# Four graph attention layers in one launch: ELU's residual sum, slope of the first layer's rows, entry waits and step order

**Profile.** One profiled execution on the slowest core, in us unless ns is written; L12 is line 12 of the kernel. 1 busy time (PEld: TensorE's weight loads), 2 busy tenths in 40 slices (PEclk: granted clock), 3 DMA queues, 4 the chain that ended last, 5 costly groups with the idle time before them and its releaser, 6 DMA issues. The chain is left out here.

```text
span 335.0 us, 7451 instructions; the slowest of 8 cores (333.3 to 335.0 us)
## 1 busy us (share of the span) xinstructions
PE 296.8 (89%) x2652; PEld 223.2 (67%) x2652; DVE 256.5 (77%) x621; ACT 223.5 (67%) x527; POOL 76.9 (23%) x128
## 2 busy tenths in 40 slices
PE   0789977899999997999877899999977899999993
PEld 0658745666687676789645667579854576687773
DVE  2459884598898898998795498998959748887734
ACT  1147724499897688869685078765875949978821
POOL 2110311250000105537831010634864000000000
PEclk9999999799999999999999999999997999999998
DMA  6990003526350073000000430044000071800101
GB/s 135 287 298 2 2 1 64 125 45 146 66 124 3 1 166 87 0 3 4 4 2 0 108 81 0 3 95 97 2 2 0 0 164 36 182 2 31 34 2 63
DMA packets 14954, 20.68 MB, mean 62 GB/s; under 512 B 2371, under 2 KB 7750, under 8 KB 14918
## 3 DMA queue, kind: packets, MB, share of 16 engines
q1 hardware_dynamic: 14918, 20.20, 25.3%
HBM read 6.56 MB, written 1.05 MB: 23 GB/s over the span
## 5 line engine op out<-in xcount | busy, mean ns | idle before, releaser
L797 DVE CUSTOM_DVE_ANT_0 probs<-pscore,mask 128x512 f32<-128x512 f32 x128 | 84.2, 685 | 21.6 <-issue 18.5
L668 ACT ACTIVATE probs<-probs,shift 128x512 f32<-128x512 f32 x128 | 91.6, 718 | 12.2 <-DVE shift L797 12.0
L1039 PE MATMUL ptrans<-ident,probs 128*128 128x128 f32 x544 | 79.1, 276 | 7.7 <-ACT probs_t L677 4.7
L1039 PEld LDWEIGHTS ptrans<-ident,probs 128*128 128x128 f32 x544 | 62.6, 141 | 27.6 <-issue 11.9
L1032 PE MATMUL pscore<-stack 96*128 96x512 f32 x128 | 57.0, 485 | 5.1 <-DVE shift L797 2.9
L677 ACT ACTIVATE probs_t<-ptrans 128x512 f32<-128x512 f32 x82 | 47.4, 592 | 8.8 <-PE ptrans L1039 8.1
L1065 PE MATMUL pout<-probs_t,val 128*32 128x256 f32 x512 | 32.0, 392 | 1.3 <-ACT val L602 1.3
L402 DVE COPY probs_t<-ptrans 128x512 f32<-128x512 f32 x46 | 31.0, 684 | 2.7 <-PE ptrans L1039 2.6
L1032 PEld LDWEIGHTS pscore<-stack 96*128 96x128 f32 x128 | 22.8, 191 | 12.5 <-DVE shift L797 4.8
L1135 PE MATMUL ptrans<-part,edges 128*128 128x66 bf16 x768 | 25.7, 193 | 0.1
L1135 PEld LDWEIGHTS ptrans<-part,edges 128*128 128x128 bf16 x768 | 24.4, 97 | 1.9 <-issue 1.5
(11 more groups left out here) (136 smaller groups left out, 491.9 us busy)
## 6 DMA issues: line engine op xcount, KB each, us to landing
stack<-split SPq DMA_DIRECT2D x96, 128.0 KB, 2.4
probs_t<-in_adj SPq DMA_DIRECT2D x2, 1024.0 KB, 9.8
x<-in_x SPq DMA_DIRECT2D x8, 128.0 KB, 4.9
result<-hn SPq DMA_DIRECT2D x4, 256.0 KB, 2.2
w_v<-in_wv SPq DMA_DIRECT2D x2, 256.0 KB, 7.6
w_qk<-in_wg SPq DMA_DIRECT2D x1, 512.0 KB, 4.0
ot<-in_w0t SPq DMA_DIRECT2D x1, 256.0 KB, 3.1
w_s<-in_w SPq DMA_DIRECT2D x1, 256.0 KB, 5.6
```

What stands on the lines that cost most here:

```text
L668: sc.activation(buf[:, :], buf[:, :], ACT.Exp, scale=-1.0, bias=shift[g][:, step[2]:step[2] + 1], accum_out=sums[g][:, b, t, head:head + 1 ...
L797: vec.tensor_tensor_reduce(out=probs[turn(step, SCORES) % RING][:, :], in0=pscore[turn(step, SCORE_BANKS) % 3][:, :], in1=mask[g][:, t, :] ...
L1039: last = nc.tensor.transpose(dst[:, P * c:P * c + P], src[:, P * c:P * c + P], ident[:, :])
```

**Starting point.**

| | us |
|---|---|
| time, median of 3 runs (range) | 337.83 (337.01 to 339.35) |
| the profiled execution: its time / span of its slowest core | 336.75 / 335.0 |
| spans of the eight cores | 333.3 to 335.0 |
| busy TensorE / VectorE / ScalarE / GpSimd | 296.8 / 256.5 / 223.5 / 76.9 |
| TensorE idle before its first matmul, waiting for VectorE's normalised rows | 9.8 |
| TensorE idle for normalised rows over the whole span | 12.3 |

**Computes.**

```python
h = jnp.maximum(_layernorm(x, axis=-1), 0.0)
x = x + L0(h)   # hidden = h @ w; e = leaky_relu(s1 + s2.T, 0.1) masked; softmax(e) @ hidden; elu
h = jnp.maximum(_layernorm(x, axis=-1), 0.0)
x = x + L1(h)   # 8 heads of 32: softmax(q k.T / sqrt(32), masked) v; relu(...) @ Wo
h = jnp.maximum(_layernorm(x, axis=-1), 0.0)
x = x + L2(h)   # 8 heads: softmax(leaky_relu(s_i + s_j, 0.2), masked) @ h; elu
h = jnp.maximum(_layernorm(x, axis=-1), 0.0)
x = x + L3(h)   # 8 heads as L1, then gate = sigmoid([c, x] @ Wg.T + bg); gate * x + (1 - gate) * c
```

**Patch.** ELU no longer uses GpSimd: behind the minimum VectorE adds max(z, 0) to x, and once ScalarE has the exponential it adds exp - 1 to x. For three of the eight rows of tiles of layer 0 (LEAKS: graph 0 tiles 0 and 1, graph 1 tile 0) ScalarE adds s1 and applies the slope in one `Prelu` activation in place of two VectorE passes. `norm` signals each tile, the first `ht` waits tile by tile, and products on `ht` wait chunk by chunk (`vp` and `rows` as `v0` and `qk` below). TABLE is new (w0 stands first), as are MOVERS, EDGES and every DELAY, which now has an entry for GpSimd too.

```diff
 TABLE = """
-ht:0.0 stats:0 norm:0 ht:0.1 w0:0 v0:0.0 v0:0.1 mask:0 v0:0.2 v0:0.3 stats:1 s2:0 ht:1.0 norm:1 e:0.0 ht:1.1 v0:1.0
-v0:1.1 mask:1 v0:1.2 e:0.1 v0:1.3 e:0.2 tr:0.0 tr:0.1 e:0.3 s2:1 pv0:0.0 tr:0.2 e:1.0 pv0:0.1 e:1.1 tr:0.3 elu:0.0
-pv0:0.2 pv0:0.3 tr:1.0 e:1.2 elu:0.1 elu2:0.0 tr:1.1 elu2:0.1 pv0:1.0 stats:2 tr:1.2 pv0:1.1 pv0:1.2 ht:2.0 ht:2.1
...
+w0:0 ht:0.0 ht:0.1 v0:0.0 v0:0.1 v0:0.2 v0:0.3 stats:0 mask:0 s2:0 ht:1.0 ht:1.1 norm:0 stats:1 lk:0.0 v0:1.0 norm:1
+v0:1.1 e:0.0 lk:0.1 e:0.1 v0:1.2 mask:1 v0:1.3 tr:0.0 e:0.2 tr:0.1 s2:1 pv0:0.0 e:0.3 tr:0.2 pv0:0.1 lk:1.0 tr:0.3
+e:1.0 elu:0.0 e:1.1 pv0:0.2 pv0:0.3 elu2:0.0 tr:1.0 e:1.2 elu:0.1 elu2:0.1 stats:2 tr:1.1 pv0:1.0 tr:1.2 ad:0 norm:2
+pv0:1.1 pv0:1.2 ht:2.0 ht:2.1 qk:2.0.0 e:1.3 qk:2.0.1 vp:2.0 lk:1.1 maskt:0.0 elu:1.0 tr:1.3 elu2:1.0 pv0:1.3
+elu:1.1 sc:2.0 elu2:1.1 stats:3 vp:2.1 sc:2.1 tr:2.0 sc:2.2 wa:0 qk:2.1.0 sc:2.3 sc:2.4 tr:2.1 sc:2.5 tr:2.2
...
+sc:7.28 tr:7.22 pv:7.1 no:7.0 sc:7.29 tr:7.23 tr:7.24 tr:7.25 sc:7.30 pv:7.2 sc:7.31 tr:7.26 tr:7.27 ri:7.1 tr:7.28
+tr:7.29 ga:7.0 tr:7.30 pv:7.3 tr:7.31 cn:7.0 ga:7.1 rb:7.1 no:7.1 cn:7.1 gate:7.0 gate:7.1
 """
...
 MOVERS = {
     0: "aaaa",
-    1: "aadd",
-    2: "aaddaadaadadadddaadaaaddaddaaada",
-    3: "daaaadadaaadddddaadaaaaaaaadaada",
-    6: "adaadddadadaadaadaaaaaaadaaaaada",
-    7: "aaaddaaadadaddaaaadaaaaaadddaada",
+    1: "aaad",
+    2: "aadaadaaadaadadaddaadadadaadaaaa",
+    3: "adaaaaaaaaaadaaaaadaaaaaaaaaaddd",
+    6: "aaaadaaaaaaddaaaaaaaaaaaadaaaddd",
+    7: "adaddadaadaaddaaaadaaddaaaddddda",
 }
-EDGES = {4: "daddaada", 5: "ddddaada"}
+EDGES = {4: "dadddada", 5: "ddaddada"}
+
+LEAKS = {0: "aadd", 1: "addd"}
...
-    "e": {"scores_moved": "dve", "probs_ready": "act"},
+    "e": {"scores_moved": "dve", "probs_ready": "act"}, "lk": {},
...
-    "elu": {"elu_min": "dve", "elu_exp": "act"}, "elu2": {"elu_ready": "dve", "xsum_ready": "pool"},
+    "elu": {"elu_min": "dve", "relu_ready": "dve", "elu_exp": "act"}, "elu2": {"xsum_ready": "dve"},
...
+def leaks(step):
+    return LEAKS[step[1]][step[2]] == "a"
...
+def portion(event, step, k, n):
+    return n * (COUNT[event, step] - 1) + k + 1
...
-                if kind == "elu2":
-                    j = step[2]
-                    half = slice(2 * j, 2 * j + 2)
-                    pool.wait_ge(S["elu_ready"], done("elu_ready", step))
-                    gp.tensor_tensor(x[g][:, half, :], z[g][:, half, :], x[g][:, half, :], ALU.add)\
-                        .then_inc(S["xsum_ready"], 1)
...
+                if kind == "lk" and leaks(step):
+                    t = step[2]
+                    score = ("e",) + step[1:]
+                    buf = probs[turn(score, SCORES) % RING]
+                    act.wait_ge(S["scores_moved"], done("scores_moved", score))
+                    sc.activation(buf[:, :], buf[:, :], ACT.Prelu, bias=val[g][:, t, D:D + 1], alpha=SLOPE0)\
+                        .then_inc(S["leaky_ready"], 1)
                 if kind == "e":
                     t = step[2]
                     buf = probs[turn(step, SCORES) % RING]
-                    act.wait_ge(S["scores_moved"], done("scores_moved", step))
+                    if leaks(step):
+                        act.wait_ge(S["leaky_ready"], done("leaky_ready", ("lk",) + step[1:]))
+                    else:
+                        act.wait_ge(S["scores_moved"], done("scores_moved", step))
                     sc.activation(buf[:, :], buf[:, :], ACT.Exp, bias=small[g][:, 4 + t:5 + t],
                                   accum_out=small[g][:, 8 + t:9 + t]).then_inc(S["probs_ready"], 1)
...
                 if kind == "norm":
                     dve.wait_ge(S["rstd_ready"], done("rstd_ready", ("stats", v)))
                     for t in range(NT):
-                        ins = vec.tensor_scalar(hn[g][:, t, :], x[g][:, t, :], mv[g][:, t, 0:1], rstd[g][:, t:t + 1],
-                                                op0=ALU.subtract, op1=ALU.mult)
-                    ins.then_inc(S["normed"], 1)
+                        vec.tensor_scalar(hn[g][:, t, :], x[g][:, t, :], mv[g][:, t, 0:1], rstd[g][:, t:t + 1],
+                                          op0=ALU.subtract, op1=ALU.mult).then_inc(S["normed"], 1)
...
                     s1 = val[g][:, t, D:D + 1]
-                    vec.scalar_tensor_tensor(out=sm[:, t:t + 1], in0=sm[:, t:t + 1], scalar=-1.0,
-                                             in1=s1, op0=ALU.mult, op1=ALU.subtract)
-                    vec.tensor_scalar(buf[:, :], buf[:, :], s1, None, op0=ALU.add).then_inc(link_dve, 1)
+                    ins = vec.scalar_tensor_tensor(out=sm[:, t:t + 1], in0=sm[:, t:t + 1], scalar=-1.0,
+                                                   in1=s1, op0=ALU.mult, op1=ALU.subtract)
+                    if not leaks(step):
+                        ins = vec.tensor_scalar(buf[:, :], buf[:, :], s1, None, op0=ALU.add)
+                    ins.then_inc(link_dve, 1)
                     dve.wait_ge(link_dve, w.next_link())
-                    vec.scalar_tensor_tensor(out=sm[:, 4 + t:5 + t], in0=sm[:, t:t + 1], scalar=SLOPE0,
-                                             in1=sm[:, t:t + 1], op0=ALU.mult, op1=ALU.min)
-                    vec.scalar_tensor_tensor(out=buf[:, :], in0=buf[:, :], scalar=SLOPE0, in1=buf[:, :],
-                                             op0=ALU.mult, op1=ALU.max).then_inc(S["scores_moved"], 1)
+                    ins = vec.scalar_tensor_tensor(out=sm[:, 4 + t:5 + t], in0=sm[:, t:t + 1], scalar=SLOPE0,
+                                                   in1=sm[:, t:t + 1], op0=ALU.mult, op1=ALU.min)
+                    if not leaks(step):
+                        ins = vec.scalar_tensor_tensor(out=buf[:, :], in0=buf[:, :], scalar=SLOPE0, in1=buf[:, :],
+                                                       op0=ALU.mult, op1=ALU.max)
+                    ins.then_inc(S["scores_moved"], 1)
...
                     vec.tensor_scalar(ez[g][:, half, :], z[g][:, half, :], 0.0, None, op0=ALU.min)\
                         .then_inc(S["elu_min"], 1)
+                    vec.scalar_tensor_tensor(out=x[g][:, half, :], in0=z[g][:, half, :], scalar=0.0,
+                                             in1=x[g][:, half, :], op0=ALU.max, op1=ALU.add).then_inc(S["relu_ready"], 1)
                 if kind == "elu2":
                     half = slice(2 * step[2], 2 * step[2] + 2)
                     dve.wait_ge(S["elu_exp"], done("elu_exp", ("elu",) + step[1:]))
-                    vec.scalar_tensor_tensor(out=z[g][:, half, :], in0=ez[g][:, half, :], scalar=-1.0,
-                                             in1=z[g][:, half, :], op0=ALU.add, op1=ALU.max)\
-                        .then_inc(S["elu_ready"], 1)
+                    dve.wait_ge(S["relu_ready"], done("relu_ready", ("elu",) + step[1:]))
+                    vec.scalar_tensor_tensor(out=x[g][:, half, :], in0=ez[g][:, half, :], scalar=-1.0,
+                                             in1=x[g][:, half, :], op0=ALU.add, op1=ALU.add)\
+                        .then_inc(S["xsum_ready"], 1)
...
                 if kind == "ht":
                     j = step[2]
-                    pe.wait_ge(S["normed"], done("normed", ("norm", v)))
                     for t in range(NT):
+                        if j == 0:
+
+                            pe.wait_ge(S["normed"], portion("normed", ("norm", v), t, NT))
                         last = nc.tensor.transpose(bank[:, P * t:P * t + P], hn[g][:, t, P * j:P * j + P], ident[:, :])
                     last.then_inc(S["ht_made"], 1)
                     if L > 0 and j == 1:
 
                         pe.wait_ge(w_loaded[L], 16 * W_LOADS[L])
-                if kind in ("v0", "vp", "rows", "qk"):
-                    pe.wait_ge(S["ht_ready"], done("ht_ready", ("ht", v, 1)))
                 if kind == "v0":
                     t = step[2]
                     pe.wait_ge(w0_loaded, 16)
                     pe.wait_ge(S["w0_ready"], done("w0_ready", ("w0", 0)))
                     for c in range(DC):
+                        pe.wait_ge(S["ht_ready"], done("ht_ready", ("ht", v, c)))
                         last = mm(bank[:, 0:D + 2], hts[:, c, P * t:P * t + P], w0_s[:, c, :],
                                   start=c == 0, stop=c == DC - 1)
...
                     for c in range(DC):
+                        pe.wait_ge(S["ht_ready"], done("ht_ready", ("ht", v, c)))
                         last = mm(bank[:, :], wp[:, c, P * b:P * b + P], hts[:, c, :], start=c == 0, stop=c == DC - 1)
                     last.then_inc(S["qk_made"], 1)
...
```

More of the change, by code:

```diff
@@ L64 @@
 TABLE = """
-ht:0.0 stats:0 norm:0 ht:0.1 w0:0 v0:0.0 v0:0.1 mask:0 v0:0.2 v0:0.3 stats:1 s2:0 ht:1.0 norm:1 e:0.0 ht:1.1 v0:1.0
-v0:1.1 mask:1 v0:1.2 e:0.1 v0:1.3 e:0.2 tr:0.0 tr:0.1 e:0.3 s2:1 pv0:0.0 tr:0.2 e:1.0 pv0:0.1 e:1.1 tr:0.3 elu:0.0
-pv0:0.2 pv0:0.3 tr:1.0 e:1.2 elu:0.1 elu2:0.0 tr:1.1 elu2:0.1 pv0:1.0 stats:2 tr:1.2 pv0:1.1 pv0:1.2 ht:2.0 ht:2.1
```

(41 more changed lines are left out.)

**After the run.** Change in run time: -4.0%.

The changed kernel takes 325.2 us against 337.9 us before: ratio 0.960, 95% interval 0.9575 to 0.963. One of its four executions took 342.3 us, with the cores of one die at a granted clock of 0.90 to 0.96, and is left out of the ratio.

A forecast was written before the change was run, and what follows sets the result against it. TensorE was taken to bound the kernel, 296.8 of 335.0 us busy. 337.83 less 2.6 for the start and 1.3 for layer entries gave 333.9 us, range 330.5 to 337.5.

The forecast's parts named there:

- start 2.6: Before the first value matmuls: w0 and tile-wise transposes let them begin at 10.9, not 13.80; 2.9 us earlier, 2.6 kept.
- layer entries 1.3: Chain into the normalisation: VectorE addition for GpSimd's and tile-wise waits shorten it by 1 us or more; TensorE gains 1.3.
- that evens out: VectorE gains 8 passes of 0.69, loses three first-layer rows and eight moves, which ScalarE takes on; no net term.
- a few short waits: Part of the slower case: the new order loses a few short waits too, given no size of their own.
- slack: VectorE (256.5 us busy) and ScalarE (223.5) were said to have slack except near layer entries.
- three terms, 9.7, 0.5 and 0.6: At the start: last normalised tile about 9.7, remaining transposes half a microsecond, ScalarE's copy 0.6; first value matmul at 10.9.
- the predicted passes: In ELU: GpSimd's addition of 1.27 us becomes a VectorE one of 0.69; VectorE gains 8 passes of 0.69.
- the forecast's way to 342 us: First layer: each of three Prelu rows reloads ScalarE's table twice at 1.28 us, plus lost short waits; slower: 0.08.

**Why the prediction was wrong.**

The kernel became 12.6 us faster (337.9 to 325.2 us, ratio 0.960), where 3.9 were predicted. The direction was right and the size was not.

**The step that failed** is the one that gave the new schedule no term of its own. The sum was start 2.6, layer entries 1.3, and "that evens out" for the moves between ScalarE and VectorE. The new order of steps appeared only as a thing that might lose "a few short waits". Measured, the schedule is the largest term, but only beside the new code. New code with the old step order, delays and engine assignments took 333.8 us; old code with the new ones 337.9; both together 325.2. So the schedule is worth 0 with the old code and 8.6 us with the new. That the new code with the old schedule took almost exactly the forecast 333.9 us is luck: it gained nothing at the start, where 2.6 were forecast, and its 3.6 us all came between the first scores of the second graph and the input of visit 3 (74.63 for 77.99 us), where the layer entries of the whole kernel had been given 1.3.

**The main cause** is the fit of the assignments and the order to the shortened chains. Every engine here works through a fixed list. A step handed to an engine that is busy with something else at that place holds up TensorE, although on average VectorE is busy for 78% and ScalarE for 70% of the span; the forecast read such averages as slack. Putting back only the two tables that say which of them empties a PSUM bank or makes a head's edges brought the changed kernel from 325.2 to 338.9 us, and the three letters in which the tables of edges differ did 6.4 of it alone (331.7 us). The very tables that are worth 13.6 us there slowed the old kernel, timed beside it at 337.6, to 349.1 us. How much of the fit lies in the order and how much in the delays stays open, as these two were always changed together. Whether the passes even out (46 to 39 moves) was the wrong question; what counts is where each stands.

**The reasoning on layer entries** took TensorE's waits for normalised rows behind the start, 2.5 us (12.3 less 9.8), as the most that shorter entries could return, and gave them 1.3. This is too little even in the old order: there the code changes gave 3.6 us, and 2.5 of it was there on the median core at the first entry behind ELU (43.8 for 46.3 us). The likely reading, which no run isolates, is that a schedule made for a late arrival puts other work ahead of it and pays elsewhere, so that its trace does not show the price as a wait for the normalisation. In the new schedule the price is in the open: with waits for the whole normalised input and both transposed chunks in place of tile-wise and chunk-wise ones the kernel took 331.9 us (6.7 more), with ELU's sum back on GpSimd 328.6 (3.4 more). Not all of the first is waiting: TensorE idled 3.9 us more and was busy 2.4 us longer, at a mean granted clock of 0.976 for 0.982.

**The start** was forecast 2.9 us earlier, of which 2.6 kept. The value matmuls began at 12.05 for 13.80, 1.75 us earlier: w0's small matmuls, now first, waited until 8.48 for their operand's load and held back the transpositions. The forecast has no term for that load, which took 4.0 us from its issue at 3.13 in the kernel before and 5.2 from 3.14 here. (Its own three terms, 9.7, 0.5 and 0.6, make 10.8 and not 10.9.) By the first scores of the second graph the median core was 2.3 us ahead (25.7 for 28.0 us), close to what was forecast. On the slowest core, which sets the time, nothing was left of it (27.94 for 27.96), as its clock had fallen; core 4, at full clock throughout, came there at 25.24 for its 28.02 before.

**ELU** took the predicted passes (8 of 683 ns and 8 of 685). VectorE was to stay level and fell from 256.5 to 251.9 us busy. The forecast's own terms do not even out: 8 passes of 0.69 gained, 3 rows of 1.17 and 8 moves of 0.69 lost leave 3.5 us less. Not in them were one head more of edges (1.5 us more by the rows) and the 2.5 us by which GpSimd's sum had held up VectorE (last section).

**The slopes** on ScalarE neither reload a table (one load of 1283 ns as before) nor help: without them the kernel took 324.4 us. So the forecast's way to 342 us, two reloads for each of the three rows, did not come about.

**What to carry to other kernels.**

In a statically ordered kernel near its bound, the order, the delays and the engine of each copy are one object with the durations of the steps: do not price a new schedule at zero because its passes seem to even out, and do not judge a shorter step in the old schedule alone (3.6 us there, 12.6 with the schedule made anew). Nor is an assignment carried over from another order harmless: here the same table was worth 13.6 us in one kernel and cost 11.4 in the other. When an operation is moved to an engine's idle time, look first at when its operands land.

**What the runs showed of the hardware.**

A VectorE operation with two operands in SBUF that starts during a GpSimd addition of two SBUF operands is held up by it, and the profile shows the wait as busy time. Timeline of the kernel before (L891 is VectorE's pass of `elu2`, L548 GpSimd's):

```profile
252.16 0.69 DVE L891 SCALAR_TENSOR_TENSOR hn<-ez,hn 128x512 f32<-128x512 f32 x1
...
252.92 1.27 POOL L548 TENSOR_TENSOR x<-hn,x 128x512 f32<-128x512 f32 x1 [3.96 <-DVE hn L891]
...
253.37 1.37 DVE L891 SCALAR_TENSOR_TENSOR hn<-ez,hn 128x512 f32<-128x512 f32 x1
...
254.82 1.27 POOL L548 TENSOR_TENSOR x<-hn,x 128x512 f32<-128x512 f32 x1 [0.63 <-DVE hn L891]
254.94 1.43 DVE L814 COPY rb<-rinv 128x512 f32<-128x512 f32 x1
```

The second L891 begins 0.45 us into the addition and ends 0.55 after it, 1.37 for 0.69 us. Three of the eight met an addition (the longest took 1.80), so that L891 took 995 ns on average with a median of 686; in the changed kernel, whose sums are all on VectorE, the like rows took 685. It is not only operations with two operands: the copy L814 has one and took 1.43 us beside the next addition, where its median is 0.43. The Trainium skill, "SBUF — State Buffer", section "SBUF: two separate sides", calls the port pair that VectorE and GpSimd share an exclusive lock for the whole of an instruction, taken, among others, by a VectorE operation with two SBUF inputs; by that rule, the trace agrees.

A wait of a microsecond can cost nearly three. In one run of the changed kernel, core 2 got the normalised rows of its second graph a microsecond later than core 4. Core 2, TensorE's timeline and then its busy time by stretch (the third number from the end is the mean granted clock, where 1.00 is 2.4 GHz):

```profile
19.77 1.64 PE L1004 MATMUL pmisc<-ident,hn 128*128 128x128 f32 x8 [1.36 <-DVE hn L778]
21.76 5.41 PE L1015 MATMUL pmisc<-w_s,ht 128*128 128x258 f32 x16 [0.34 <-ACT ht L609]
...
27.94 0.62 PE L1022 MATMUL pmisc<-ident,val 128*128 128x128 f32 x4
```

```profile
16.00:20.00 4.00, 2.07 (x11) 1.28 (x9) 2.61 (x9) 1.37 (x3) 2.04 (x2) 1.00 0.94 294
20.00:28.00 8.00, 7.66 (x33) 5.96 (x33) 5.92 (x21) 5.23 (x13) 0.00 (x0) 0.79 0.68 203
```

Core 4:

```profile
18.74 1.64 PE L1004 MATMUL pmisc<-ident,hn 128*128 128x128 f32 x8 [0.54 <-DVE hn L778]
20.73 3.73 PE L1015 MATMUL pmisc<-w_s,ht 128*128 128x258 f32 x16 [0.34 <-ACT ht L609]
...
25.24 0.62 PE L1022 MATMUL pmisc<-ident,val 128*128 128x128 f32 x4
```

```profile
16.00:20.00 4.00, 2.89 (x15) 1.76 (x14) 2.75 (x6) 1.39 (x4) 2.04 (x2) 1.00 0.94 290
20.00:28.00 8.00, 7.66 (x45) 6.41 (x44) 7.38 (x24) 7.38 (x18) 0.00 (x0) 1.00 0.58 175
```

TensorE of core 2 was busy for 2.07 of the 4 us before, that of core 4 for 2.89; then core 2's mean granted clock was 0.79, part of it at 1.2 GHz, and the same 16 matmuls took 5.41 for 3.73 us. At the end of this core 2 is 2.7 us behind (27.94 for 25.24). The other cores of this run fall in with these two: cores 6 and 7 had waited 1.47 and 0.96 us for the rows, got a clock of 0.79 and took 5.06 and 5.41 us for the 16 matmuls; cores 0, 1, 3 and 5 had waited 0.51 us at most, kept a clock of 1.00 and took 3.73 to 3.91. Over the whole run core 4 (clock 1.000) took 318.7 us and core 2 (0.982) 323.3. The launch is as slow as its slowest core, so such stretches count in full. They do not explain why the changed kernel is faster than the one before, which ran at 0.986 to 0.991 where the slowest core after had 0.982. They are part of why a late entry costs more than its wait: the new schedule with the old code kept TensorE busy for 298.2 us, the changed kernel for 294.1.
